# Reordering the value projection and the q/k transposes at the end of a tile's period

### Which function is being tuned?

```python
for i in range(DEPTH):                       # 6
    x = attn_layer(shift_tokens(x), Wqkv[i], q_scale[i], k_scale[i], Wo[i]) + x
    x = ffn_layer(shift_tokens(x), ln_g[i], ln_b[i], W1[i], b1[i], W2[i], b2[i]) + x

def attn_layer(x, Wqkv, qs, ksc, Wo):
    q, k, v = split(x @ Wqkv)                # 16 heads of 64
    q, k = rotary(l2norm(q) * qs), rotary(l2norm(k) * ksc)
    return local_attention(q, k, v) @ Wo     # windows of 32 tokens
def ffn_layer(x, g, bln, W1, b1, W2, b2):
    a, gate = split((layernorm(x) * g + bln) @ W1 + b1)
    return a * gelu(gate) @ W2 + b2
```

### What was edited?

V's first projection goes ahead of the two transposes of k, its second ahead of the two of q, and the transposes of q come last of this group. In periods with a hidden layer, its first part stays behind the transposes of k, its second comes ahead of the transposes of q, and its third behind them. The lists of TensorE, ScalarE and of the bank turns are changed alike. No instruction is added or removed.

```diff
@@ list of bank turns @@
             if is_tile(t + 1):
                 turns += [("qk", t + 1, 0), ("qk", t + 1, 1)]
             if job(t, 4) is not None:
-                turns += [("gate", job(t, 4), 0), ("val", job(t, 4), 0)]
+                turns += [("gate", job(t, 4), 0), ("val", job(t, 4), 0), ("gate", job(t, 4), 1), ("val", job(t, 4), 1)]
             if is_tile(t + 1):
                 turns += [("qk", t + 1, 2), ("qk", t + 1, 3)]
             if job(t, 4) is not None:
-                turns += [("gate", job(t, 4), 1), ("val", job(t, 4), 1), ("gate", job(t, 4), 2), ("val", job(t, 4), 2)]
+                turns += [("gate", job(t, 4), 2), ("val", job(t, 4), 2)]
@@ TensorE @@
                     if is_tile(t + 1):
+                        project_v(t + 1, 0)
                         turn_qk(t + 1, 0)
                         turn_qk(t + 1, 1)
                     if job(t, 4) is not None:
                         hidden(job(t, 4), 0)
                     if is_tile(t + 1):
-                        project_v(t + 1, 0)
-                        turn_qk(t + 1, 2)
-                        turn_qk(t + 1, 3)
+                        project_v(t + 1, 1)
                     if job(t, 4) is not None:
                         hidden(job(t, 4), 1)
                     if is_tile(t + 1):
-                        project_v(t + 1, 1)
+                        turn_qk(t + 1, 2)
+                        turn_qk(t + 1, 3)
                     if job(t, 4) is not None:
                         hidden(job(t, 4), 2)
@@ ScalarE @@
                     if is_tile(t + 1):
+                        copy_v(t + 1, 0)
                         copy_qk(t + 1, 0)
                         copy_qk(t + 1, 1)
                     if job(t, 4) is not None:
                         gelu(job(t, 4), 0)
                     if is_tile(t + 1):
-                        copy_v(t + 1, 0)
-                        copy_qk(t + 1, 2)
-                        copy_qk(t + 1, 3)
+                        copy_v(t + 1, 1)
                     if job(t, 4) is not None:
                         gelu(job(t, 4), 1)
                     if is_tile(t + 1):
-                        copy_v(t + 1, 1)
+                        copy_qk(t + 1, 2)
+                        copy_qk(t + 1, 3)
```

### Where does the old version spend its time?

One profiled execution on the slowest core, in us unless ns is written; L12 is line 12 of the kernel. 1 busy time (PEld: TensorE's weight loads), 2 busy tenths in 40 slices (PEclk: granted clock), 3 DMA queues, 4 the chain that ended last, 5 costly groups with the idle time before them and its releaser, 6 DMA issues. The chain is left out here.

```text
span 4513.5 us, 159955 instructions
## 1 busy us (share of the span) xinstructions
PE 4049.5 (90%) x69386; PEld 2706.1 (60%) x69386; DVE 2952.2 (65%) x4406; ACT 2690.6 (60%) x4867; POOL 2415.2 (54%) x2162
## 2 busy tenths in 40 slices
PE   6789999999999999999999999999999995588887
PEld 4556676666666666766666666666666662122223
DVE  4566666767666666666666666666666764477755
ACT  5455666666666666666666656666656663266665
POOL 3375656656566666566665656666666650211105
PEclk9989999999999999999999999999999997599978
DMA  0123222332222322223222232222232221211100
GB/s 27 54 59 82 61 69 60 77 81 66 64 63 69 87 70 62 70 58 97 64 63 64 63 88 66 71 63 67 65 79 60 68 62 31 42 26 25 28 11 23
DMA packets 163965, 271.59 MB, mean 60 GB/s; under 512 B 40228, under 2 KB 49444, under 8 KB 162244
## 3 DMA queue, kind: packets, MB, share of 16 engines
q1 hardware_dynamic: 163272, 261.39, 23.2%
HBM read 23.96 MB, written 4.19 MB: 6 GB/s over the span
## 5 line engine op out<-in xcount | busy, mean ns | idle before, releaser
L1377 POOL TENSOR_TENSOR tr_qm<-tr_qm,tr_qn 128x1024 f32<-128x1024 f32 x384 | 907.1, 2373 | 324.6 <-DVE tr_qn L1654 324.3
L1767 ACT ACTIVATE tr_sqr<-ps 128x512 f32<-128x512 f32 x768 | 457.3, 596 | 653.6 <-PE ps L1434 620.3
L1371 POOL TENSOR_TENSOR tr_qm<-tr_qm,tr_rn 128x1024 f32<-128x1024 f32 x384 | 723.8, 1906 | 15.1
L1434 PE MATMUL ps<-tr_whi,tr_xhi 128*128 128x512 f32 x1152 | 561.0, 487 | 34.4 <-POOL tr_wlo L1392 23.1
L1651 DVE TENSOR_TENSOR tr_qm<-ps,tr_rope 128x512 f32<-128x512 f32 x768 | 526.6, 686 | 74.8 <-ACT tr_sqr L1767 55.3
L1654 DVE TENSOR_TENSOR tr_qn<-ps,tr_rope 128x512 f32<-128x512 f32 x768 | 521.9, 680 | 0.0
L1536 PE MATMUL ps<-ident,tr_qm 128*128 128x128 f32 x3072 | 431.5, 281 | 55.8 <-ACT tr_pt L1793 47.5
L1662 DVE TENSOR_REDUCE tr_ss<-tr_sqr 128x16 f32<-128x1024 f32 x384 | 463.5, 1207 | 0.0
L1671 DVE TENSOR_REDUCE tr_nmx<-ps 128x8 f32<-128x512 f32 x384 | 247.3, 686 | 328.3 <-PE ps L1476 328.3
L1793 ACT ACTIVATE tr_pt<-ps 128x512 f32<-128x512 f32 x384 | 209.1, 595 | 421.5 <-PE ps L1503 421.5
L1434 PE MATMUL ps<-tr_wlo,tr_xhi 128*128 128x512 f32 x1152 | 458.7, 398 | 0.9 <-issue 0.9
(11 more groups left out here) (235 smaller groups left out, 7352.3 us busy)
## 6 DMA issues: line engine op xcount, KB each, us to landing
tr_v<-tr_tv SPq DMA_DIRECT2D x1152, 128.0 KB
tr_v<-tr_tv SPq DMA_DIRECT2D x672, 64.0 KB
tr_wraw<-in_tr_wqkv SPq DMA_DIRECT2D x6, 1536.0 KB
tr_xs<-xa SPq DMA_DIRECT2D x48, 128.0 KB, 2.4
tr_xf<-xa SPq DMA_DIRECT2D x48, 128.0 KB, 2.3
tr_xs<-xa SPq DMA_DIRECT2D x48, 127.8 KB, 3.0
tr_xf<-xa SPq DMA_DIRECT2D x48, 127.8 KB, 2.3
sm_qs<-sm_hi SPq DMA_DIRECT2D x64, 64.0 KB
```

What stands on the lines that cost most here:

```text
L1371: nc.gpsimd.tensor_tensor(x, x, rn[:, n % 2, i, :].unsqueeze(2).broadcast_to([128, HEADS, DH]), ALU.mult).then_inc(scaled, 1)
L1377: nc.gpsimd.tensor_tensor(x, x, qn[:, 2 * i:2 * i + 2, :], ALU.add).then_inc(add_done, 1)
L1434: last = nc.tensor.matmul(out, x[:, par, tokens], wt[:, col:col + CH], start=(k == 0), stop=(k == 2))
L1767: nc.scalar.activation(sqr[:, i, :], PK[i % 2], ACT.Square).then_inc(sq_done, 1)
```

### What were the times without the change?

| what | value |
|---|---|
| time, median of 3 | 4518.24 us (4501.77 to 4518.69) |
| the profiled execution: its time, its span | 4515.73 us, 4513.5 us |
| TensorE busy (PE) | 4049.5 us, 90% |
| VectorE (DVE) | 2952.2 us, 65% |
| ScalarE (ACT) | 2690.6 us, 60% |
| GpSimd (POOL) | 2415.2 us, 54% |
| mean granted TensorE clock | 0.959 of full speed |

### What did the forecast say?

TensorE, over 90% busy, was taken to bound the kernel. The moved wait was to gain nothing and hidden-layer periods -0.1 us over 48 periods, 5 us, giving 4514 us, 8 times in 10 between 4470 and 4560.

### Faster or slower?

The edit cost 1.1% of the run time.

The changed kernel takes 4563.12 us (median of 4, 4560.32 to 4573.91) against 4518.47 us beside it (median of 4, 4501.77 to 4521.07): a ratio of 1.0111, 95% interval 1.0081 to 1.0141, or 44.65 us slower. The profiled execution has a span of 4558.2 us.

What follows compares the result with a forecast made beforehand.

Steps and rivals of the forecast that it cites:

- the sum: In the period shown, q's copy ends at 27.51 us and the next item starts at 27.6, against 27.58 before.
- The wait changes its place and stays as long: TensorE's 0.25 us wait ahead of the k transposes moves behind the q transposes, with its length unchanged.
- I expect nothing, within 0.1 us a period, from three periods of four: Periods without a hidden layer: no change within 0.1 us each, as the wait only moves.
- The hidden-layer periods get shorter: Every fourth period, with the hidden layer: estimated -0.1 us each over 48 periods, 5 us.
- as was allowed for: The 0.6 us wait ahead of the hidden layer's first matmul remains or grows, behind copies of V and k.
- what was to repay it: In hidden-layer periods, V's second projection covers the GELU; with the first matmul's wait, estimated -0.1 us a period.
- The strongest way to slower, q's copy 0.3 us later: Behind the q transposes: a copy 0.3 us later than summed costs 58 us, giving 4576 us.

### Why was the prediction wrong: the sum stopped at the next item?

The main cause: the change made the kernel 44.65 us slower (4518.47 to 4563.12), mostly through two side effects further on, in other stretches than the one it was meant for. About half is a collision of VectorE with GpSimd at the start of each layer: with the rotary tables made one period early the changed kernel took 4529.24 us, 33.88 less, while the same move gave the kernel before only 11.35 us. The difference, 22.5 us, is what the collision costs, give or take some 10 us by the spread of the runs; in the traces the five periods concerned grew by 20.1 us. The other half is the 21.5 us that remain between these two kernels. By their traces about 10 us of it are scores that stop for late instructions, 6 us the moved wait, which came out slightly longer than the old one, and 5 us are spread over the rest of the periods.

Point by point:

- *The wait changes its place and stays as long.* Right, within the 0.1 us that were allowed. The wait ahead of the transposes of k (47.5 us of recorded idle time in the whole run) went, and 14.5 us ahead of output, 13.9 ahead of mean, 13.9 ahead of variance and 4.8 ahead of scores came, 47.1 together. The next item is recorded 4.55 us after the weights' transposes, 4.61 before, but its first matmul is recorded 0.10 us longer, so that what follows comes some 0.05 us later in a period, 6.3 us over the run (tables early in both). With mean, variance and output in banks of their own the kernel got 53.8 us faster (4529.24 to 4475.43, tables early in both): that is what the moved wait costs net; the wait that the change took away in front was recorded as long.
- *"I expect nothing, within 0.1 us a period, from three periods of four."* This step failed. It added up one period to the start of the item behind the turns of q and took all that comes later as given. The medians bear it out for the usual period (19.62 to 19.59 us with output alone, 18.18 to 17.94 with variance and output, but 14.21 to 14.47 with the mean), the means do not: 19.55 to 19.93, 18.45 to 18.65, 14.77 to 15.47 us. The forecast looked at one period and had no term for those that differ from it.
- *What it lacked first: who starts first at a layer's start.* VectorE makes six small tables there while GpSimd is about to scale the next tile. Before, the last one started together with the scaling and took 0.28 us; after, VectorE came to the tables some 0.4 us later against GpSimd (the first of them 1.02 us ahead of the scaling instead of 1.43 to 1.48), and two operations took 1.98 us each, five times in the run. This agrees with the Trainium skill, "SBUF — State Buffer", section "SBUF: two separate sides": a VectorE operation with two SBUF inputs and a GpSimd operation that reads SBUF lock the same port pair, and the later one waits for the whole instruction of the other.
- *What it lacked second: how far TensorE's queue is ahead.* The scores wait for the last copy of q. Ahead of the scores that follow a hidden-layer period that copy used to be done 2.23 us before TensorE's queue passed this wait; now q comes last and it is done 0.10 us before. The queue passes the wait 1.40 us ahead of these scores instead of 1.88, and where they stop, the load of the instructions that they need starts 0.19 us ahead of them instead of 0.76 (medians). Idle time of the scores put down to issue rose from 29.7 to 43.3 us, and the scores took 13.8 us longer in sum. With the wait for the last copy moved to the middle of the scores (in the changed kernel with early tables and the hidden layer's third part in banks of its own) the stops fell from 43.9 to 19.9 us, and the time from 4532.27 to 4493.78 us.
- *The hidden-layer periods get shorter.* Right in sign and near in size, -0.17 us on the mean, over 48 periods 8 us, where 5 were forecast; but partly by luck. The wait ahead of the hidden layer's first matmul grew from 28.6 to 42.9 us, as was allowed for, and what was to repay it, the stretch behind the weights' transposes, got only 2.3 us shorter in sum. Most of the rest, 6.2 us, came in the scores of these periods, of which the forecast said nothing.
- *The strongest way to slower, q's copy 0.3 us later.* A figure not far from the result (4576 us), for a reason that is not there: the item behind q's copy is recorded 0.06 us earlier, and what follows its first matmul some 0.05 us later, not 0.3.

Not settled: that the collision and the late instructions cost time was shown by a run each, but no run takes away only the lateness that the change added, since the kernel before has such stops too. The shares of the second half are read from one trace of each kernel, and the 5 us spread over the rest have no cause shown.

### What carries over to other kernels?

A sum that is even for the usual period says nothing of the rare ones: compare means with medians over all periods, and go through the places where two engines that share nothing in the program start side by side. When an item that others wait for is moved to the end of a stage, follow its copy to every later wait, also to one that was long satisfied: TensorE's queue is held up there, and with it the next instructions. A wait that comes from two banks used in turn can be taken away with a bank that is free at that time (54 us here).

### What was not expected of the hardware?

- Two-input operations of VectorE on SBUF took 1.98 us instead of 0.28 to 0.34 us beside GpSimd's multiplications; a reduction of one SBUF input ran beside the same GpSimd work at 1.21 us as ever.
- Instruction loads are not always hidden in dense stretches. The scores' 128 matmuls with their weight loads take about 1.5 us, a load that stops them 2.2 to 3.1 us from its start until the matmuls go on, and a stop lasted up to 2.4 us. The Trainium skill, "Runtime: NRT & Kernel Launch", section "Instruction fetch mechanics", has blocks of 16 KiB, which these transfers show, and calls the cost of crossing into one mostly hidden. By count that holds here, with 34 stops at the scores of the changed kernel beside 552 transfers; those that do show took 43.3 us.
- Recorded idle time can understate a wait. Ahead of the transposes of k 0.25 us of idle time were recorded, while the weights' transposes and the next block started 24.32 - 22.97 = 1.35 us apart before and 8.91 - 8.06 = 0.85 us after, when there is no wait: 0.50 us. For the stops within the scores this does not hold: there 24.0 us less of recorded idle time made the scores 24.3 us shorter.
